# A decoder block on one core: every engine's step as one list of small tasks, with the softmax division moved behind attention

**Profiler page.** How to read it: one execution, slowest core, us unless ns; L and a number is a source line. 1 busy time by engine, 2 the same in 40 slices (tenths; PEclk the granted TensorE clock), 3 DMA queues, 4 the chain that set the end, 5 groups by cost and what they waited for, 6 DMA issues and landing times.

```text
span 855.8 us, 11462 instructions
## 1 busy us (share of the span) xinstructions
PE 753.3 (88%) x3392; PEld 582.4 (68%) x3392; DVE 688.3 (80%) x1399; ACT 425.1 (50%) x843; POOL 390.8 (46%) x486
## 2 busy tenths in 40 slices
PE   2978999889986999879997999879998899979986
PEld 2865777568764876657774777658766687747774
DVE  4896779887899779897798878997798957987774
ACT  4562666256634556336652566345563375424451
POOL 0266236642646317562366426463175623565131
PEclk9998999999999999999999999999999899998999
DMA  7603201130111302012011301013020100111010
GB/s 228 190 2 74 50 22 53 36 83 5 37 37 49 74 0 74 25 49 49 25 49 48 74 0 42 32 49 74 0 74 25 49 1 26 49 50 26 0 50 25
DMA packets 15478, 40.65 MB, mean 47 GB/s; under 512 B 3680, under 2 KB 4192, under 8 KB 15456
## 3 DMA queue, kind: packets, MB, share of 16 engines
q1 hardware_dynamic: 13808, 40.38, 17.4%
q10 hardware_dynamic: 1648, 0.01, 0.1%
HBM read 31.99 MB, written 8.39 MB: 47 GB/s over the span
## 4 chain that ended last, share of the span: by engine, by line
PE 34%; DVE 29%; issue 14%; POOL 13%; DMA 5%; ACT 2%; DVEq 1%; SPq 1%; POOLq 0%; ACTq 0%
DMA x_in<-in_x_dram 5%; PE z L939 5%; PE z L940 5%; PE z L943 5%; DVE prob L1416 2%; PE work L955 2%; DVE r L1304 2%; PE work L960 2%; POOL fin L583 2%; PE work L1050 2%; PE work L956 2%; DVE cs L381 2%; DVE cs L1263 2%; DVE tt L379 2%; POOL tt L516 2%
## 5 line engine op out<-in xcount | busy, mean ns | idle before, releaser
L476 POOL TENSOR_TENSOR per_row<-per_row,minus_half 128x2 f32<-128x2 f32 (+1 forms) x48 | 38.7, 805 | 136.8 <-DVE per_row L1349 57.7
L955 PE MATMUL work<-wo_hi,pt_hi 128*128 128x512 f32 x128 | 60.7, 474 | 31.9 <-ACT pt_hi L710 31.9
L487 POOL TENSOR_TENSOR gs<-gs,cs 128x256 f32<-128x256 f32 x32 | 30.5, 958 | 90.0 <-DVE cs L1241 90.0
L548 POOL TENSOR_TENSOR fs<-fs 128x512 f32<-128x512 f32 x24 | 51.6, 2148 | 36.1 <-ACT fs L707 33.8
L769 ACT ACTIVATE prob<-work,per_row 128x512 f32<-128x512 f32 x64 | 43.2, 687 | 32.0 <-DVE per_row L1408 32.0
L955 PEld LDWEIGHTS work<-wo_hi,pt_hi 128*128 128x128 f32 x128 | 27.8, 217 | 45.9 <-ACT pt_hi L710 36.2
L956 PE MATMUL work<-wo_lo,pt_hi 128*128 128x512 f32 x128 | 56.7, 443 | 0.0
L939 PE MATMUL z<-xt_hi,wr_hi 128*128 128x512 f32 x128 | 53.2, 415 | 1.7 <-DVE r L1241 0.8
L1437 DVE TENSOR_TENSOR pt_lo<-work,pt_hi 128x512 fp32r<-128x512 f32 x64 | 41.5, 684 | 16.1 <-ACT pt_hi L775 16.1
L939 PE MATMUL z<-xt_hi,wf_hi 128*128 128x512 f32 x128 | 52.3, 409 | 0.0
L939 PE MATMUL z<-xt_hi,wc_hi 128*128 128x512 f32 x128 | 51.6, 403 | 0.0
(11 more groups left out here) (193 smaller groups left out, 2352.7 us busy)
## 6 DMA issues: line engine op xcount, KB each, us to landing
x_in<-in_x_dram SPq DMA_DIRECT2D x16, 512.0 KB, 6.7
res<-in_x_dram SPq DMA_DIRECT2D x32, 256.0 KB, 3.8
cx<-in_ctx_dram SPq DMA_DIRECT2D x32, 256.0 KB, 3.8
out_dram<-fin SPq DMA_DIRECT2D x32, 256.0 KB, 3.2
prob<-in_L_attn_Wf_dram SPq DMA_DIRECT2D x1, 1024.0 KB, 9.6
res<-in_L_attn_Wr_dram SPq DMA_DIRECT2D x1, 1024.0 KB, 13.4
prob<-in_L_ffn_weight_dram SPq DMA_DIRECT2D x1, 1024.0 KB, 5.6
res<-in_L_attn_Wo_dram SPq DMA_DIRECT2D x1, 1024.0 KB, 5.5
```

The source lines that it names most:

```text
L476: pool.tensor_tensor(out_ap, in_ap, minus_half[:, 0:width], ALU.pow).then_inc(done, 1)
L548: pool.tensor_tensor(fs[:, 0, :], fs[:, 0, :], fs[:, e, :], ALU.add).then_inc(hsq_done, 1)
L955: pe.matmul(Y[q][:, :], rh_hi[:, k, cut], wo_hi[:, k, :], start=(k == 0), stop=False)
```

**Starting point.**

| what | before |
|---|---|
| median of 3 runs | 858.7 us (858.1 to 859.16) |
| profiled execution, its time | 857.79 us |
| profiled execution, its span | 855.8 us |
| TensorE (PE) busy | 753.3 us, 88% of the span |
| VectorE (DVE) busy | 688.3 us, 80% |
| ScalarE (ACT) busy | 425.1 us, 50% |
| GpSimd (POOL) busy | 390.8 us, 46% |
| chain that ended last | PE 34%, DVE 29%, issue 14%, POOL 13%, DMA 5% |

**Reference program.**

```python
# layer 1: gated scan along rows
r, f, c = silu(x @ Wr), sigmoid(x @ Wf), silu(x @ Wc)
h[s] = f[s] * h[s-1] + (1 - f[s]) * c[s]
y = r * rmsnorm(h, ln_scale) @ Wo
# layer 2: attention on a latent of 128
theta_x = theta_w @ ctx + theta_b;  phi_x = phi_w @ x + phi_b;  g_x = g_w @ x + g_b
p = softmax(theta_x^T @ phi_x);  t_x = (p @ g_x)^T
y = out_w @ relu(layernorm over (128, 512) of t_x * gamma + beta) + out_b + ctx
# layer 3: ternary feed-forward
y = (layernorm(x) * gamma + beta) @ ternary(W)^T + bias
```

**Modification.** Each engine's program is now one flat list of small tasks per part (`start`, `step`, `tail`) in another order, and each task waits for the one tile that it reads or overwrites.

- Gates: the first 12 of the 48 gate chunks of pair i+1 are issued at the end of step i, in and before the output mix, which is split into its high and low parts by tile and by half. The transposes of the next x come earlier too.
- Softmax: the exponentials are no longer divided by the row sum before they are transposed. TensorE transposes the broadcast reciprocals (`turn_rinv`, four per batch), ScalarE copies them to SBUF (`rinv_copy`), and VectorE multiplies the attended result once per batch (`t_divide`).
- Feed-forward: ScalarE centres the rows (`centre_c`) where VectorE centred and scaled them; gamma is now applied in `z_high` and `z_low`, which work on 256 columns at a time rather than 512.
- Start and tail: the same lists of tasks, without the filler matmuls (`keep_warm`). Loads in the start are ordered and awaited piece by piece.

```diff
+            def rinv_copy(n):
+                act.wait_ge(rinv_t, n + 1)
+                need(act, t_x_done, n)
+                act.activation(rinv_bc[:, :], SC[0][:, :], ACT.Copy).then_inc(rinv_bc_done, 1)
 
...
+            def centre_c(n, b, s):
+
+                act.wait_ge(c_mean_done, n * ST + (s + 1))
+                act.activation(fz[:, s, :], res[:, b * ST + s, :], ACT.Identity, bias=c_mean[:, s:s + 1])\
+                   .then_inc(zg_done, 1)
+
+            def z_high(n, k):
+                w = (W[3], W[0])[k // 2]
+                at = k * ST * P
+                act.wait_ge(zg_t, n * 2 + (k // 2 + 1))
+                act.activation(cz_hi[:, at:at + ST * P], w[:, at % D:at % D + ST * P], ACT.Copy,
+                               scale=gamma_c[:, k:k + 1]).then_inc(z_hi_done, 1)
...
-            def turn_prob(n):
-                pe.wait_ge(prob_done, n * KT + KT)
-                for j in range(KT):
-                    for k in range(KT):
-                        mm = pe.transpose(W[j][:, k * P:(k + 1) * P], prob[:, k, j * P:(j + 1) * P], ident[:, :])
-                    mm.then_inc(prob_t, 1)
...
+            def turn_prob(n, j):
+                for k in range(KT):
+                    if j == 0:
+                        pe.wait_ge(exp_done, n * KT + (k + 1))
+                    mm = pe.transpose(SC[j][:, k * P:(k + 1) * P], prob[:, k, j * P:(j + 1) * P], ident[:, :])
+                mm.then_inc(prob_t, 1)
+
+            def turn_rinv(n):
+
+                pe.wait_ge(rinv_done, n + 1)
+                pe.wait_ge(pt_lo_done, n * KT + 1)
+                for k in range(KT):
+                    mm = pe.transpose(SC[0][:, k * P:(k + 1) * P], rinv[:, k:k + 1].to_broadcast([P, P]), ident[:, :])
+                mm.then_inc(rinv_t, 1)
+
+            def attend_high(n, j):
+                pe.wait_ge(pt_hi_done, n * KT + (j + 1))
+                pe.matmul(W[4][:, :], g_hi[:, j, :], pt_hi[:, j, :], start=(j == 0), stop=False)
+                pe.matmul(W[4][:, :], g_lo[:, j, :], pt_hi[:, j, :], start=False, stop=False).then_inc(at_hi, 1)
+
+            def attend_low(n, j):
+                pe.wait_ge(pt_lo_done, n * KT + (j + 1))
+                pe.matmul(W[4][:, :], g_hi[:, j, :], pt_lo[:, j, :], start=False, stop=(j == KT - 1))\
+                  .then_inc(at_lo, 1)
 
...
-            FILLS = ((6, 4, 6, 0, 4, 2, 4, 2, 2, 2, 0), (1, 0, 5, 1, 2, 1, 2, 2, 0, 1, 1))
-
-            WARM = ((13, 6, 14, 0, 6, 0, 10, 6, 0, 0, 0), (0, 0, 8, 0, 0, 5, 3, 12, 0, 1, 0))
...
-                def fill(count):
-                    if with_gates:
-                        gates(i, at[0], count)
-                        at[0] += count
-                    else:
-                        keep_warm(count)
-
-                fill(fills[0])
-                projections(n, b, fill, fills[9])
-                turn_g(n, b)
-                fill(fills[1])
...
-            def step(i, load_next):
-                back(i, 0, True)
-                back(i, 1, True)
-                mix_out(i, load_next)
...
+            def step(i, more):
+                n0, n1 = i * 2 - 2, i * 2 - 1
+                theta_high(n0, 0, 0)
+                gates(i, 12, 5)
+                g_high(n0, 0, 0)
+                gates(i, 17, 1)
...
+                turn_prob(n0, 0)
+                turn_prob(n0, 1)
+                turn_prob(n0, 2)
+                turn_prob(n0, 3)
+                attend_high(n0, 0)
+                attend_high(n0, 1)
+                attend_low(n0, 0)
+                gates(i, 23, 1)
+                attend_high(n0, 2)
+                attend_low(n0, 1)
+                turn_rinv(n0)
+                attend_high(n0, 3)
+                attend_low(n0, 2)
+                attend_low(n0, 3)
+                gates(i, 24, 2)
+                g_high(n1, 1, 0)
+                gates(i, 26, 1)
+                mean_over(n0)
...
+                if more: transpose_x(i + 1, 1)
+                gates(i, 47, 1)
+                if more: gates(i + 1, 0, 1)
+                attn_out_high(n1, 0)
+                attn_out_low(n1, 0)
+                attn_out_high(n1, 1)
+                if more: transpose_x(i + 1, 2)
+                if more: transpose_x(i + 1, 3)
+                attn_out_low(n1, 1)
+                if more: gates(i + 1, 1, 5)
+                turn_z(n1, 0)
+                if more: gates(i + 1, 6, 2)
+                turn_z(n1, 1)
+                if more: gates(i + 1, 8, 2)
+                feed_high(n1, 0)
+                feed_high(n1, 1)
+                if more: gates(i + 1, 10, 1)
+                feed_low(n1, 0)
+                feed_low(n1, 1)
+                mix_high(i, 0, 0)
+                mix_high(i, 1, 0)
+                mix_low(i, 0, 0)
+                if more: gates(i + 1, 11, 1)
+                mix_high(i, 2, 0)
+                mix_high(i, 0, 1)
+                mix_high(i, 1, 1)
+                mix_low(i, 1, 0)
+                mix_high(i, 3, 0)
+                mean_sq(i, more)
+                mix_low(i, 2, 0)
+                mix_low(i, 3, 0)
+                mix_low(i, 0, 1)
...
+            def tail(n0, n1):
+                theta_high(n0, 0, 0)
+                theta_high(n0, 0, 1)
+                g_high(n0, 0, 0)
...
-            def row_scale(n, k):
-                dve.wait_ge(rinv_done, n * KT + (k + 1))
-                dve.tensor_scalar(prob[:, k, :], prob[:, k, :], rinv[:, k:k + 1], None, ALU.mult)\
-                   .then_inc(prob_done, 1)
...
+            def row_norm(n):
+                dve.wait_ge(exp_done, n * KT + KT)
+                dve.reciprocal(rinv[:, :], rsum[:, :]).then_inc(rinv_done, 1)
...
+            def t_divide(n):
+                dve.wait_ge(at_lo, n * KT + KT)
+                dve.wait_ge(rinv_bc_done, n + 1)
+                dve.tensor_tensor(gt[:, :], W[4][:, :], rinv_bc[:, :], ALU.mult).then_inc(t_x_done, 1)
...
-                    dve.wait_ge(c_mean_done, n * ST + (s + 1))
-                    dve.scalar_tensor_tensor(out=fz[:, s, :], in0=res[:, b * ST + s, :], scalar=c_mean[:, s:s + 1],
-                                             in1=gamma_bc[:, :], op0=ALU.subtract, op1=ALU.mult)\
-                       .then_inc(zg_done, 1)
...
+            def z_low(n, k):
+                at, w = k * ST * P, W[3] if k < 2 else W[0]
+                dve.wait_ge(z_hi_done, n * KT + 2 * (k // 2 + 1))
+                dve.scalar_tensor_tensor(out=cz_lo[:, at:at + ST * P], in0=w[:, at % D:at % D + ST * P],
+                                         scalar=gamma_c[:, k:k + 1], in1=f32(cz_hi[:, at:at + ST * P]),
+                                         op0=ALU.mult, op1=ALU.subtract).then_inc(z_lo_done, 1)
```

More of the change, by code:

```diff
@@ L419, in _ @@
[L419 to L435, removed]
@@ new lines, in first_ctx, with start @@
+            def first_ctx():
+                sp.wait_ge(pj_rows_done, 6)
+                load_ctx(0)
+            def start():
+                load_x(0)
+                load_weight(prob[:, :, :], rows(wf), w_here[F])
+                load_weight(cx[:, :, :], rows(wc)[:, 0:2, :], w_here[C][0])
+                load_weight(fin[:, :, :], rows(wc)[:, 2:4, :], w_here[C][1])
+                load_weight(res[:, :, :], rows(wr), w_here[R])
+                load_x(1)
+                load_ffn()
+                load_wide()
+                load_out_w()
+                load_projection(1)
+                load_projection(2)
+                load_projection(0)
+                load_wo()
+                first_ctx()
+                first_res(0)
+                first_res(1)
@@ L455, in _ @@
+            def step(i, more):
+                n0, n1 = i * 2 - 2, i * 2 - 1
+                if more: load_x(i + 1)
+                load_ctx(n1)
+                store(n0)
+                load_ctx(i * 2)
+                load_res(n0, 0)
+                load_res(n1, 1)
+                store(n1)
+            def tail(n0, n1):
+                load_ctx(n1)
+                store(n0)
+                store(n1)
+            start()
             with sp.Fori(1, PAIRS - 1) as i:
@@ L586, in back @@
[L586 to L619, removed]
@@ new lines, in step @@
+            def step(i, more):
+                n0, n1 = i * 2 - 2, i * 2 - 1
+                ctx_plus(n0, 0, 0)
+                even_g(i, 0)
+                even_g(i, 1)
+                ctx_plus(n0, 0, 1)
+                up0_product_c(i, 0)
+                up0_product_f(i, 0)
+                up0_product_c(i, 1)
+                even_g(i, 2)
+                norm_t(n0)
+                if more: norm_x(i + 1)
+                up0_product_f(i, 1)
+                fin_sum(n0, 0, 0)
+                up0_product_c(i, 2)
+                fin_sum(n0, 0, 1)
+                up0_product_c(i, 3)
+                up0_product_f(i, 2)
+                up0_product_f(i, 3)
+                norm_c(n0)
+                ctx_low(n1, 0)
+                up_join(pool, i, 1)
+                up_product_f(pool, i, 1)
```

(228 more changed lines are left out.)

1701 lines of the change are left out of this document (978 added, 723 removed).

**Predicted.** TensorE was taken to bound the step. From 858.7 us, 33 us for seven steps and 6 us for the start were taken off, with zero for the tail: 820 us, between 795 and 846 us.

**Effect.** The edit saved 9.9% of the run time.

| what | before | after |
|---|---|---|
| median | 858.4 us (858.01 to 859.16, 4 runs) | 772.89 us (772.67 to 776.57, 4 runs) |
| ratio | 1 | 0.9012, 95% interval 0.8998 to 0.9025 |
| span of the profiled execution | 855.8 us | 770.9 us |
| one step | 99.6 us | 86.6 us |

What follows compares the result with a forecast made beforehand.

Steps and rivals of the forecast that it cites:

- what bounds the steps: In a step of about 96 us, TensorE is busy 86.2 us and VectorE 80.1 us, so TensorE sets the time.
- early gates fill the mix: Output mix at a step's end: 12 of 48 next-step gate chunks go where TensorE is busy only 14.0 of 20 us.
- half of its 9.8 us of gaps: Seven steps: half of TensorE's idle time per step was expected to go, 4.7 us a step net, 33 us in all.
- the 1 us of added transposes: Steps: four more TensorE transposes per batch were expected to cost about 1 us a step.
- a step of 96 us: Seven steps of about 96 us were taken to make up most of the 855.8 us span.
- needs about 74 us and has slack: VectorE per step: softmax scaling and centring save 8.4 us, an estimated 2 us comes back, leaving about 74 us of work.
- The start: Start of the kernel: finer waits and work of the next pair should give 6 us.
- The tail: End of the kernel: filler matmuls go and the attention chain shortens, but the clock may fall; counted as zero.
- The feared case: Interleaved engines wait on each other, steps gain nothing, tail loses some 15 us at half clock: 874 us; chance of slower 0.12.

**Why the prediction was right in direction and too small.**

**The main cause.** TensorE bounds the steps in both kernels. In the old one its in-order list stood still 10.0 us of every 99.6 us step and ran part of the rest at half speed. The new order puts tasks that are ready, above all gate products of the next pair, where it used to wait, and lets each task wait for its own piece, so that less in the list holds up what stands behind it; with the new arithmetic the rows that it waits for come sooner. Now TensorE is busy 86.6 of 86.7 us at a granted clock of 1.00, and seven steps are 88.8 us shorter, which is more than all of the gain of the span (84.9 us).

**No part does it alone.** With the new order and fine waits, but the softmax scaling and the centring on VectorE as before, the kernel took 820.6 us (steps of 92.8 us). With the new arithmetic in the old order it took 862.0 us (99.6 us), with the fine waits in the old order 848.8 us (98.2 us), and with the whole change but coarse waits 861.4 us (98.9 us). So the gains don't add: the new arithmetic is worth nothing in the old order and 47.7 us (820.6 to 772.9) in the new one. One combination is missing, the old order with both the fine waits and the new arithmetic. So of the order only the early gates are shown to be needed, not the rest of it.

**Right: what bounds the steps, and that early gates fill the mix.** The prediction said that TensorE bounds them, and that 12 gate chunks of the next pair go where it waits. With these chunks put behind the mix again, the kernel took 818.2 us, 7.2 us a step more. With 12 superfluous matmuls a pair it took 787.9 us: 2.0 of their 2.8 us a pair show, so TensorE does set the step.

**Wrong: "half of its 9.8 us of gaps".** That was the mis-sized term: 4.7 us a step were forecast, 13.0 us measured. No row stood behind the half. Nor does the sum come out: half is 4.9 us, and less the 1 us of added transposes it is 3.9 us. All gaps closed (10.0 to 0.1 us), and the busy time fell as well, by 3.0 us, which the sum had left out. About 1.7 us of that is the clock, as an estimate: a mean granted clock of 0.79 over 8 us is some 3.4 us at 0.50, behind the pause of 3.1 us at the first operand of the mix, and at 1.00 the same work would have taken half of that. What the rest is wasn't found; in the run with the old arithmetic in the new order TensorE was busy 88.2 us although its granted clock was 1.00. Other pauses of over 3 us show the same: in the run with coarse waits one of 3.4 us is followed by matmuls 0.42 us apart and not 0.23 us, and with only the context's wait made coarse one of 3.3 us cost 4.6 us a step. Such a pause costs more than its own length.

**Wrong: a step of 96 us.** The row that the sum rested on was a window of 96 us chosen by eye, at a granted clock of 1.00. The step is 99.6 us at 0.98. The sum hardly suffered, since the gaps are nearly the same (9.8 and 10.0 us); but the window hid the half-speed time, and with it a part of the gain. A window for a sum has to be cut at an instruction that comes once a step.

**Half right: VectorE "needs about 74 us and has slack".** It was busy 73.6 us a step after the change, but the number came out by luck. The 74 us started from the 80.1 us of the window and not from the 83.7 us of the step, and took off 6.4 us. With the new arithmetic in the old order VectorE's work fell by 4.2 us only, to 79.5 us; the other 5.9 us came with the new order, in which single instructions took less time (last section). VectorE's lighter work was also treated as relief off the path, since TensorE bounds the step. But results of VectorE that TensorE waits for come sooner as well: with the softmax scaling alone back on VectorE the kernel took 798.7 us, with new waits of TensorE for scaled rows (0.8 us a step). In the old order the same relief is lost. There TensorE ran about twice as long at a granted clock of 0.50 (some 6 us a step), and the chain that ended last went through ScalarE's longer run of centring, squares and copies to VectorE's late scan levels.

**Start and tail.** The start was to give 6 us. Up to its mark it is 5.1 us longer, and its marks don't cut the same work: the new start has done 15 gate matmuls of the next pair, 9 of the mix and 16 transposes more, and 10 filler matmuls fewer. TensorE's gaps in it are the same (23.8 and 24.2 us). So a gain of 6 us isn't shown there. The tail was counted as zero and gave 1.2 us: its granted clock fell from 0.99 to 0.89 without the filler matmuls, and it was no longer for that. The feared case, a slower tail and no gain in the steps, didn't come about.

The Trainium skill's page "Perfetto Trace Analysis", section "Optimization Strategy", says that where the most-contended engine changes over time, interleaving the regimes may help as well as work within each. This case agrees: at the end of the old step VectorE was busy 7.96 of 8 us and TensorE 4.90 us, and mixing gate products into that stretch is worth 7.2 us a step. The same page of the Trainium skill, section "Identifying the Most-Contended Engine", calls matmul busy time a bad measure of how close TensorE is to its roofline. That agrees too: at 86.6 busy us of 86.7, twelve more matmuls found some 0.8 us a step of hidden room.

**What to carry to other kernels.**

Judge a re-ordering by the first instruction in each in-order list that can't start: ready work behind it earns nothing, so pieces of other stages belong ahead of a wait, and a piece must not wait for the whole tile. Lighter work on an engine that isn't the bottleneck pays if the order lets its results reach the bottleneck sooner; here the same arithmetic was worth 0 us in one order and 48 us in the other. Cut windows at an instruction that recurs once a step before a sum is built on them.

**What the runs showed of the hardware that wasn't expected.**

The same instructions of VectorE took less time in the new order. With the new arithmetic in both, one step's 160 instructions were busy 79.5 us in the old order and 159 took 73.6 us in the new one. Of the kernel before, three VectorE instructions and the GpSimd work beside them (start, us, engine):

```profile
397.86 2.41 POOL L567 TENSOR_TENSOR cx<-cx,res 128x1024 f32<-128x1024 f32 x1
397.92 2.37 DVE L1229 SCALAR_TENSOR_TENSOR per_row<-a_mv,per_row 128x4 f32<-128x4 f32 x1 [1.22 <-POOL per_row L476]
...
464.37 2.98 POOL L583 TENSOR_TENSOR fin<-res,bias_bc 128x512 f32<-128x512 f32 x2
464.71 1.48 DVE L379 TENSOR_TENSOR tt<-fs,cs 128x504 f32<-128x504 f32 x1
466.22 1.66 DVE L381 TENSOR_TENSOR cs<-tt,cs 128x504 f32<-128x504 f32 x1
```

Of after, the same three, with no GpSimd instruction under way:

```profile
385.60 0.15 DVE L1731 SCALAR_TENSOR_TENSOR per_row<-a_mv,per_row 128x4 f32<-128x4 f32 x1
...
421.03 0.68 DVE L384 TENSOR_TENSOR tt<-fs,cs 128x504 f32<-128x504 f32 x1
421.75 0.68 DVE L391 TENSOR_TENSOR cs<-tt,cs 128x504 f32<-128x504 f32 x1
```

A sum on four elements took 2.37 us beside a GpSimd instruction of 2.41 us and 0.15 us without one, and a scan level of 128x504 took 1.66 and 0.68 us. GpSimd beside it isn't enough by itself: in the old order with the new arithmetic the first of the two scan instructions took 0.70 us with GpSimd at work on the same sum. No run changed GpSimd's work alone, so the cause is read from the traces and not tried.
